# Order of the head transposes between the projections in the first attention

## What was changed

In a step TensorE formerly turned heads 0 and 1, then projected the queries (12 matmuls of 512 columns), computed two scores, and turned heads 2 and 3. Now it turns head 0, does half of the query projection, turns head 1, does the other half, turns head 2, computes two scores, and turns head 3. The output projection is cut in two halves as well, with the transposes of the gated queries between them. The copies of ScalarE and VectorE follow this order: those of heads 2 and 3 come ahead of two exponentials on ScalarE. The layer-norm transposes of the first 16 tiles move from the middle of the step to behind the heads, VectorE normalises one tile further ahead, the first query weights are split two steps earlier, and the wait for the causal mask moves to its first user.

```diff
-            for pair in ((0, 1), (2, 3)):
-                turned += [("p", s, h) for h in pair] if has(s) and s % TPB > 0 else []
-                turned += [("n", s + 7)] if pair[0] == 0 and 0 <= s + 7 < TILES else []
+            turned += [("p", s, h) for h in range(GRP)] if has(s) and s % TPB > 0 else []
+            turned += [("n", s + 7)] if 0 <= s + 7 < TILES else []
...
-            return {0: [(i, "kv", 0)], 1: [(i, "kv", 1)], 4: [(i, "q", p) for p in range(4)],
+            return {0: [(i, "kv", 0)], 1: [(i, "kv", 1)], 4 if i > 0 else 2: [(i, "q", p) for p in range(4)],
...
             @block.tensor
-                def project_q(m):
+                def project_q(m, ks):
...
-                    for k in range(KC):
+                    for k in ks:
...
-                def project_out(s):
+                def project_out(s, hs):
...
                     if has(s):
                         turn_probs(s, 0)
+                    if has(s + 2):
+                        project_q(s + 2, (0, 1))
+                    if has(s):
                         turn_probs(s, 1)
-                    if 0 <= s + 7 < TILES:
-                        pe.wait_ge(*t_free("n", s + 7))
-                        norm.turn(pe, s + 7, t_bank("n", s + 7), g.ident)
                     if has(s + 2):
-                        project_q(s + 2)
+                        project_q(s + 2, (2, 3))
+                    if has(s):
+                        turn_probs(s, 2)
                     if has(s + 1):
                         scores(s + 1, (0, 1))
                     if has(s):
-                        turn_probs(s, 2)
                         turn_probs(s, 3)
                         if s % TPB < TPB - 1:
                             outer(s)
                         if s % TPB > 0:
                             carried(s)
+                    if 0 <= s + 7 < TILES:
+                        pe.wait_ge(*t_free("n", s + 7))
+                        norm.turn(pe, s + 7, t_bank("n", s + 7), g.ident)
+                    if has(s - 1):
+                        project_out(s - 1, (0, 1))
                     if has(s + 1):
                         turn_gated(s + 1)
                     if has(s - 1):
-                        project_out(s - 1)
+                        project_out(s - 1, (2, 3))
...
             @block.scalar
                     if has(s):
                         turn_probs(s, 0)
-                        turn_probs(s, 1)
                     if r == 1:
                         copy_kv(k, 0)
-                    if 0 <= s + 7 < TILES:
-                        norm_high(s + 7)
+                    if has(s):
+                        turn_probs(s, 1)
...
                     if has(s + 2):
                         copy_q(s + 2)
+                    if has(s):
+                        turn_probs(s, 2)
+                        turn_probs(s, 3)
                     if has(s + 1):
                         exponentials(s + 1, (0, 1))
                     if has(s):
-                        turn_probs(s, 2)
-                        turn_probs(s, 3)
                         split_diag(s)
...
             @block.vector
                     if has(s):
                         turn_probs(s, 0)
-                        turn_probs(s, 1)
...
-                    if has(s + 1):
-                        maxima(s + 1, (0, 1))
+                    if has(s):
+                        turn_probs(s, 1)
                     if has(s + 2):
                         max_q(s + 2)
                     if has(s):
+                        turn_probs(s, 2)
+                    if has(s + 1):
+                        maxima(s + 1, (0, 1))
+                    if has(s):
+                        turn_probs(s, 3)
                         add_diag(s)
-                        turn_probs(s, 2)
-                        turn_probs(s, 3)
...
+                    if 0 <= tile < TILES:
+                        if (tile + 1) % TPB > 0:
+                            norm.normalise(ve, tile + 1, x_tile(g, tile + 1))
+                        norm.low(ve, tile, t_bank("n", tile), *xs_at("kv", tile // TPB, tile % TPB)[::-1])
```

More of the change, by code:

```diff
@@ L747, in _ @@
             def _(pe):
-                def project_q(m):
+                def project_q(m, ks):
                     i = m // (B * TPB)
                     slot = u_turn["q", m] % RING
-                    pe.wait_ge(s_xs[slot].sem, s_xs[slot].at("q", m))
-                    pe.wait_ge(s_qraw.sem, s_qraw.at(m - 1))
-                    pe.wait_ge(s_add.sem, s_add.at(m - 4))
-                    for k in range(KC):
+                    if ks[0] == 0:
+                        pe.wait_ge(s_xs[slot].sem, s_xs[slot].at("q", m))
+                        pe.wait_ge(s_qraw.sem, s_qraw.at(m - 1))
+                        pe.wait_ge(s_add.sem, s_add.at(m - 4))
+                    for k in ks:
                         if m % (B * TPB) == 0:
@@ L758, in project_q @@
                         ins = matmuls(pe, b_q[:, :], terms, fresh=k == 0)
-                    ins.then_inc(s_q.sem)
+                    if ks[-1] == KC - 1:
+                        ins.then_inc(s_q.sem)
                 def project_kv(k, h):
@@ L873, in weigh_values @@
                     matmuls(pe, b_o[:, :], block_terms([c]), fresh=c == 0).then_inc(s_pv.sem)
-                def project_out(s):
+                def project_out(s, hs):
                     i = s // (B * TPB)
[L877 to L880, removed]
+                    if hs[0] == 0:
+                        pe.wait_ge(s_olo.sem, s_olo.at(s))
+                        pe.wait_ge(s_qraw.sem, s_qraw.at(min(s + 3, S - 1)))
+                        pe.wait_ge(s_add.sem, s_add.at(s - 1))
+                    for h in hs:
                         if s % (B * TPB) == 0:
@@ L884, in project_out @@
                                                               [x[:, h, :] for x in wo]), fresh=h == 0)
-                    ins.then_inc(s_wo.sem)
+                    if hs[-1] == GRP - 1:
+                        ins.then_inc(s_wo.sem)
                 pe.wait_ge(s_con_c.sem, 4)
@@ L1081, in _ @@
                             scaled_state(s + 1)
+                    if 0 <= s + 7 < TILES:
+                        norm_high(s + 7)
                     if r == 2:
@@ L1190, in linear @@
                     ve.wait_ge(s_dlo.sem, s_dlo.at(n - 1))
+                    ve.wait_ge(s_con[5].sem, 16)
                     ve.tensor_tensor(lin[:, :].rearrange("p (h t) -> p h t", h=GRP), b_d[:, :].rearrange("p (h t) -> p h t", h=GRP),
@@ L1244, in _ @@
                     ve.tensor_copy(dst[:, :], src).then_inc(s_con_c.sem)
-                ve.wait_ge(s_con[5].sem, 16)
                 for s in STEPS:
@@ L1248, in _ @@
                     tile = s + 7
-                    if 0 <= tile < TILES:
-                        if tile % TPB == 0:
-                            norm.inverse(ve, tile // TPB)
+                    if 0 <= tile < TILES and tile % TPB == 0:
+                        norm.inverse(ve, tile // TPB)
                         norm.normalise(ve, tile, x_tile(g, tile))
@@ L1258, in _ @@
                         turn_probs(s, 0)
-                        turn_probs(s, 1)
                     if r == 1:
                         values(k, 0)
-                    if 0 <= tile < TILES:
-                        norm.low(ve, tile, t_bank("n", tile), *xs_at("kv", tile // TPB, tile % TPB)[::-1])
                     if r == 2:
```

## What the kernel has to compute

```python
B, N, HID = 4, 512, 512;  H, KV, D = 16, 4, 128          # four query heads share one key head
q, k, v = x @ Wq, x @ Wk, x @ Wv;  g = k                 # x: layer norm of the input
qs, ks = softmax(q, -1), softmax(k, -1)
gl = log_sigmoid(g) / 16
# linear attention: S = S * exp(gl_t) + ks_t v_t ;  o_gla_t = qs_t S
# causal softmax attention: rotary on q and k, y = softmax(mask(q k^T * D**-0.5)) v
out = (0.5 * y + 0.5 * o_gla) @ Wo
```

## The kernel as it stood

| | |
|---|---|
| time, median of 3 (lowest, highest) | 3223.39 us (3218.75, 3226.65) |
| the profiled execution, its own time | 3227.39 us |
| its span | 3225.6 us |
| PE, PEld busy | 2833.6 us (88%), 2395.9 us (74%) |
| DVE, ACT, POOL busy | 1862.8, 1389.3, 707.6 us |
| granted TensorE clock, mean | 0.947 |

### Its profile

The page is one execution under the profiler, slowest core; times in us unless marked ns, Lnnn a source line. Parts: engine busy times, 40 slices in busy tenths (PEclk is TensorE's granted clock), DMA queues, the critical chain, the costliest instruction groups (busy, mean ns, idle before and its releaser), DMA issues. The chain is left out here.

```text
span 3225.6 us, 44701 instructions
## 1 busy us (share of the span) xinstructions
PE 2833.6 (88%) x15405; PEld 2395.9 (74%) x15405; DVE 1862.8 (58%) x3808; ACT 1389.3 (43%) x3377; POOL 707.6 (22%) x660
## 2 busy tenths in 40 slices
PE   4778888888888888579968899999999999998999
PEld 3567667766776677468856788888888888886887
DVE  4666555555555565553435676667666666665442
ACT  3555455545445554542323444444444444443331
POOL 1344445444444454100012120101010101000000
PEclk8889999989998999779988999999999999998999
DMA  4112211111111110220020130202010101002000
GB/s 147 66 46 68 70 59 60 66 66 60 66 66 66 59 60 14 108 108 1 1 63 1 28 71 1 53 1 53 14 40 21 34 21 33 1 1 96 26 14 27
DMA packets 73007, 149.46 MB, mean 46 GB/s; under 512 B 6304, under 2 KB 39632, under 8 KB 72528
## 3 DMA queue, kind: packets, MB, share of 16 engines
q1 hardware_dynamic: 72784, 146.59, 14.6%
HBM read 125.33 MB, written 21.23 MB: 45 GB/s over the span
## 5 line engine op out<-in xcount | busy, mean ns | idle before, releaser
L1593 ACT ACTIVATE ab_prob<-psum,ab_ng 128x512 f32<-128x512 f32 x256 | 176.3, 689 | 220.5 <-DVE ab_ng L1687 217.1
L1180 DVE TENSOR_REDUCE aa_mx<-psum 128x2 f32<-128x256 f32 (+3 forms) x128 | 105.4, 823 | 224.7 <-PE psum L84 224.7
L1021 ACT ACTIVATE aa_prob<-psum,aa_mx 128x128 f32<-128x128 f32 (+3 forms) x256 | 132.6, 523 | 223.8 <-DVE aa_mx L1180 214.0
L1599 ACT ACTIVATE ab_pt_hi<-psum 128x512 fp32r<-128x512 f32 x256 | 139.3, 596 | 186.6 <-PE psum L1479 186.3
L84 PE MATMUL psum<-ab_xt_hi,ab_w_hi 128*128 128x512 f32 x512 | 206.0, 402 | 13.6 <-issue 4.9
L84 PE MATMUL psum<-aa_wq_hi,aa_xs 128*128 128x512 f32 x512 | 207.2, 470 | 0.0
L84 PE MATMUL psum<-ab_xt_hi,ab_w_lo 128*128 128x512 f32 x512 | 205.4, 401 | 0.0
L84 PE MATMUL psum<-ab_xt_lo,ab_w_hi 128*128 128x512 f32 x512 | 203.6, 398 | 0.0
L1414 POOL TENSOR_TENSOR ab_w_lo<-ab_w_raw,ab_w_hi 128x1024 fp32r<-128x1024 f32 x16 | 40.2, 2513 | 735.9 <-ACT ab_w_hi L1569 735.9
L842 PE MATMUL psum<-g_ident,aa_prob 128*128 128x128 f32 x384 | 75.0, 285 | 140.8 <-DVE aa_qt_lo L1170 115.2
L709 POOL TENSOR_SCALAR aa_prob<-aa_prob,aa_ri 128x128 f32<-128x128 f32 (+3 forms) x256 | 145.4, 580 | 223.9 <-DVE aa_ri L1186 223.9
(11 more groups left out here) (249 smaller groups left out, 8871.0 us busy)
## 6 DMA issues: line engine op xcount, KB each, us to landing
aa_xs<-xt_dram SPq DMA_DIRECT2D x112, 512.0 KB, 3.6
w_dram<-wt_a SPq DMA_DIRECT2D x1, 8448.0 KB, 23.5
xt_dram<-aa_xs SPq DMA_DIRECT2D x16, 512.0 KB, 2.9
wt_b<-w_dram SPq DMA_DIRECT2D x9, 768.0 KB, 10.3
qz_raw<-in_w SPq DMA_DIRECT2D x2, 2816.0 KB, 18.5
aa_stage<-in_Wo SPq DMA_DIRECT2D x16, 256.0 KB, 2.7
ab_w_raw<-in_wq_codes SPq DMA_DIRECT2D x8, 512.0 KB, 3.7
ab_w_sc<-in_wq_scales SPq DMA_DIRECT2D x32, 128.0 KB, 6.0
```

The lines of the kernel that those rows point to most:

```text
L1021: ac.activation(prob[:, h, 0:wide(n)], b_sc[:, h % 2, 0:wide(n)], ACT.Exp, bias=mx[:, h:h + 1], accum_out=rs[:, h:h + 1]).then_inc(s_exp.sem)
L1180: ve.tensor_reduce(mx[:, pair[0]:pair[1] + 1], b_sc[:, :, 0:wide(n)], AX_X, ALU.max, negate=True).then_inc(s_mx.sem)
L1593: ac.activation(prob[:, t % 2, :], b_sc[t % 2][:, :], ACT.Exp, bias=ng[:, t:t + 1], scale=SCALE, accum_out=rs[:, t:t + 1]).then_inc(s_exp.sem)
L1599: ac.activation(pt[0][:, :, t * P:(t + 1) * P], b_t[t % 2][:, :].rearrange("p (j t) -> p j t", j=TPB), ACT.Copy).then_inc(s_thi.sem)
```

## On the chip

The kernel now needs 5.0% less time.

The changed kernel takes 3061.2 us, median of 4 runs (3058.4 to 3064.54), against 3221.07 us in the runs beside it: ratio 0.9504, 95% interval 0.9484 to 0.9525.

A forecast was written before the change was run, and what follows sets the result against it. TensorE was taken to bound attention A, losing time to waits for transpose banks. Savings of 55, 30 and 15 us less 15 us of new waits made 85 us, giving 3140 us, range 3095 to 3200 us.

The forecast's parts named there:

- the gated queries' wait: Attention A, gated queries' transpose waiting for head 2's bank: should nearly vanish, 55 of 60 us saved.
- the heads' waits: Attention A, head transposes waiting for the bank of the turned queries: 30 us saved of 91.5 us in 31 waits.
- new waits: Attention A: shorter steps press on GpSimd's normalised probabilities, which already cost 21.3 us; 15 us of added waiting.
- the start: Start of the kernel: its reordering was counted as nothing.
- The clock term: TensorE matmuls after waits run at a lower granted clock; fewer waits should give some 15 us back.
- 25 short waits for the turned queries' low part: Second head's transpose, some 45 us: each met with 1.4 us of half a query projection, 30 us saved.
- the seven long waits: Head transposes at changes of weights, taken as some six, up to 8.3 us, ScalarE and VectorE late: these stay.
- The rival for a slower time: Exponentials behind two heads' copies delay scores of heads 2 and 3, 1.5 us in 64 steps: 3240 us; chance of slower 0.07.

## Review

### Why the prediction was too small

**What bounds the kernel: right.** It named TensorE as the limit in attention A and waits for a transpose bank as its loss. Between first and last output tile TensorE's idle time fell from 199.1 to 100.3 us, and behind the last output tile both kernels need the same 1895 us.

**The main cause, measured.** The kernel became 160 us faster (ratio 0.9504, 0.9484 to 0.9525) because TensorE no longer stands still so long while ScalarE and VectorE empty a transpose bank, and so also keeps its higher clock. In the two profiled executions, which lie 166.9 us apart, 98.8 us are idle time, 48.7 us are the same matmuls at a higher clock, and 18.6 us are a quicker start. With the query projection in one piece again the kernel took 3142.5 us, 81 us more; with the copies of heads 2 and 3 behind the exponentials and the maxima again it took 3111.3 us, 50 us more. So the gain needs both the new order of TensorE and that of the copies.

**The sum, term by term.** The prediction added 55 us (the gated queries' wait), 30 us (the heads' waits) and 15 us (clock), took off 15 us of new waits and set the start at nothing: 85 us. Measured were 64.8, 61.4 and 48.7 us, 27.3 us of new waits, and 18.6 us for the start: 166 us. The clock term is 34 us short, the heads' waits 31 us, the start 19 us and the gated queries' wait 10 us; the new waits are 12 us over.

**The clock: the term that failed most.** The prediction saw that matmuls behind a 1.93 us wait came 0.43 us apart instead of 0.23 us, and booked 15 us for it. It was 48.7 us. The mean granted clock of the stretch could be read from the trace before: 0.94 over 1208 us. Summed from the trace's clock records, TensorE was at its lower level (1.2 GHz, a granted clock of 0.50) for 153.6 us of the stretch before, in 34 pieces, and for 51.2 us after, in 7. It was busy in 125.2 us of the former and in 34.4 us of the latter. Half of that difference, 45.4 us, is an estimate of what the same work needs less, beside 48.7 us of busy time measured.

All 34 low pieces before stand at a wait: 24 began within 1.5 us behind one of 1.9 to 2.4 us, 3 inside such a one, and 7 inside one of the seven long ones (7.7 to 8.3 us). The first 27 make 92 of the 153.6 us, and in the changed kernel, where no wait of TensorE in the stretch is between 1.7 and 4.9 us long, none of them is left; its 7 low pieces all stand at the long waits. With the query projection in one piece again the lower level was back for 116.1 us and the busy time rose by 22.7 us. The test by itself: with wasted matmuls put into the old waits, 564 more than before, the kernel took 3196.4 us against 3217.8 us, faster though it does more. The Trainium skill, "TensorE: Matmul & The Clock Gate", section "HAM oscillation — how this bites in real kernels", charges time at the lower clock with the factor 1 − 1.2/2.4, a half. By that rule the trace's 102.4 us less are 51.2 us, an estimate, beside 48.7 us measured here, so the trace agrees.

**The waits of the head transposes: the short ones right, the others wrongly left out.** The prediction took 25 short waits for the turned queries' low part, some 45 us, and let half a query projection (1.4 us) cover 30 us of them. That came: in the whole stretch they were 26 with 46.6 us, and 14 with 14.7 us after, 32 us less. What failed is what it left standing. It kept the seven long waits as they were; they fell from 55.0 to 41.7 us, for half a projection runs ahead of each of them too. It expected the heads' waits for GpSimd's normalised probabilities to grow; they fell from 24.5 to 8.4 us. Together the heads' transposes waited 127.3 us before and 65.9 us after, 61.4 us less against 30 us foreseen. With the query projection in one piece again they waited 127.1 us, the long ones 56.5 us and those for GpSimd 25.1 us: the split is the cause of all three.

The prediction placed the long waits at changes of weights, where ScalarE and VectorE are late. Six of the seven stand there, but ScalarE is not at work for much of them: in each it sits idle 2.9 to 5.4 us until a transfer of the next weights has landed, and the copies of the transposes come behind that in its list. In the seventh, at 188 us, it waits 2.5 us for layer-norm statistics. One of the six, ScalarE and then TensorE:

```profile
1002.32 1.26 ACT L939 ACTIVATE aa_wq_hi<-aa_stage 128x512 fp32r<-128x512 f32 x2 [5.33 <-DMA aa_stage<-in_Wq]
1005.65 0.66 PE L842 MATMUL psum<-g_ident,aa_prob 128*128 128x128 f32 x2 [7.68 <-DVE aa_qt_lo L1170]
```

The change leaves this as it is: between first and last output tile ScalarE sat idle 25.8 us for the weights of the two projections before and 25.6 us after.

**The gated queries: right in size, the reason not settled.** The gated queries' transpose takes the bank of head 2. The 55 us came: 64.8 us of waiting went to none. The prediction gave as reason the two scores and half an output projection now standing between the two transposes. With the output projection in one piece again the kernel took 3058.5 us, the same time; with head 2 back behind the scores 3071.1 us, and neither brought the wait back, so neither piece of work is needed by itself. With the copies of heads 2 and 3 behind the exponentials and the maxima again, under TensorE's new order, 16.2 of the 64.8 us came back, in 28 steps. So the early copies, which the prediction did not count here, have a share in it; how the other 48.6 us divide between the work in between and the rest of VectorE's new list no run shows.

**The new waits: larger, and of another kind.** The prediction set 15 us of new waits for GpSimd's normalised probabilities. Instead came 19.3 us for the gated queries' low part, 4.9 us for the low part of new query weights, and 3.1 us more before the transposes of the rotated queries, 27.3 us in all. The wait for the gated queries' low part was 18.8 us with the output projection in one piece, and 28.5 us with head 2 behind the scores.

**The start: counted as nothing, it gave 18.6 us.** The first output tile came at 103.7 instead of 122.3 us. With the first query weights split late again the time was 3061.4 us, the same, and the first tile 1.9 us later; so the early weights are not it. 6.1 us stand at the first normalised tile, which no longer waits for the causal mask. Up to the first output tile TensorE idles 20.6 us less, and 16.2 us of that lie before the layer-norm transposes (35.7 us before, 19.5 us after). So the rest points to the order of the layer norm, which no run undid.

**The rival for a slower time** was that the exponentials now stand behind two copies. They do, but ScalarE's idle time before the exponentials fell, from 210.4 to 126.3 us, and among TensorE's waits in the stretch none is for an exponential. With the two copies behind the exponentials and the maxima again the kernel took 50 us more.

### What to carry to other kernels

When the engine that bounds a stage waits again and again for a bank to be emptied, put independent work of about the wait's length between the two uses, and move the copies to the front of the lists of the engines that empty the bank; here taking the first away cost 81 us, and taking two heads' copies back 50 us. Price a repeated TensorE wait with its clock: find the low stretches in the trace before, and count half of the time that TensorE is busy in them on top of the idle time. Size a group of waits by all of its entries, long and short, since a filler shortens the long ones too (by 1.9 us each here), and ask of the long ones what the emptying engine itself waits for: here it was a transfer.

### What was not expected of the hardware

Waits of only 1.9 to 2.4 us were enough to bring TensorE to its lower clock: of the 44 waits of 1.8 to 2.5 us in the stretch, 27 had a stretch at the lower clock begin inside or within 1.5 us behind them, 92 us of low clock in all, and 17 had none. Filling the waits with 564 useless matmuls left only seven such stretches, all at the long waits, and took 21 us off the kernel (3217.8 to 3196.4 us).
